# Probability matmuls in two halves of 256 queries, with the lead-in stage reordered

### What is the reference?

```python
x = x + 0.5 * ffn(layernorm(x))
x = x + attention(layernorm(x))     # softmax(q k^T / sqrt(8)) v, then out_w, out_b
x = x + 0.5 * ffn(layernorm(x))
# ffn(y) = (silu(y wg^T) * (y wu^T)) wd^T, weights int32 scaled by 1/127
```

### Which lines change?

Within a step, the probability matmuls of the step before are cut into two halves of 256 columns: one half is issued after the second of the four score pairs, the other where the whole block stood. The int32 weights are scaled ahead of the statistics of block 1, and the statistics of later blocks are taken one block at a time inside the loop. The attention weights are loaded by the sync queue and waited for two blocks later. Of batch 0, block 1 is stored in two parts, and group 0 waits only for its own rows. One more tile of maxima is taken inside the first stage, banks of the first two blocks alternate otherwise, and in the lead-in the order of projections, tiles and filling matmuls is another; the fillers are 384 columns wide for 256, and one is 512 wide. There are 24 for 20 warm-up matmuls.

```diff
-WARM_UP = 20
+WARM_UP = 24
-FILL = 256
-EARLY_MAX = {(5, 3): 0, (6, 0): 1, (6, 1): 2, (6, 2): 3, (6, 3): 4, (7, 0): 5, (7, 1): 6, (7, 2): 7, (7, 3): 8}
+FILL = 384
+EARLY_MAX = {(5, 2): 0, (5, 3): 1, (6, 0): 2, (6, 1): 3, (6, 2): 4, (6, 3): 5, (7, 0): 6, (7, 1): 7, (7, 2): 8, (7, 3): 9}
...
+def gate_pair(n, c):
+    return (3 * n + c) % 2 if n < 2 else c % 2
+
+def stored_by(b):
+    return 2 * BLOCK_STORES + STORES * b
...
+            def store_rows(n, lo, hi, sem_done):
+                for i, done in ((0, upper_done), (1, lower_done)):
+                    sp.wait_ge(done, 2 * n + 2)
+                    sp.dma_start(q_scr[0, i, lo // 2:hi // 2, n, :],
+                                 half_block(n, 0, i)[lo:hi].bitcast(F32)).then_inc(sem_done, 16)
+                    for copy in (i, HALVES)[:HALVES - i]:
+                        sp.dma_start(k_scr[0, copy, lo:hi, n * BLK:(n + 1) * BLK],
+                                     half_block(n, 1, i)[lo:hi].bitcast(F32)).then_inc(sem_done, 16)
...
-            store(0)
+            store_rows(0, 0, P, stored)
+            store_rows(1, 0, GROUP_ROWS, first_rows_stored)
             sp.wait_ge(stacks_set, 16 * 4)
             load_stacks(0)
+            store_rows(1, GROUP_ROWS, P, stored)
+            sp.wait_ge(stored, 16 * stored_by(0))
             store(1)
...
-            dve.wait_ge(x_loaded[1], 16)
-            link(block_stats(1))
-            variance(BT, KT, -1.0)
             dve.wait_ge(ffn_w_loaded, 16 * 3)
...
-            dve.wait_ge(x_loaded[2], 16)
-            for n in range(2, NBLK):
-                ins = block_stats(n)
-            link(ins)
-            variance(KT, TILES, -1.0)
-            dve.wait_ge(attn_w_loaded, 16 * 5)
+            dve.wait_ge(x_loaded[1], 16)
+            link(block_stats(1))
+            variance(BT, KT, -1.0)
             for n in range(NBLK):
...
+                if n < NBLK - 2:
+                    link(block_stats(n + 2))
+                    variance(BT * (n + 2), BT * (n + 3), -1.0)
...
-            def pv(u, g, c, s):
-                pe.wait_ge(exp_done, GH * (STEPS * u + s + 1))
-                if s == 0:
-                    if past(u):
+            def pv(u, g, c, s, part):
+
+                if part == 0:
+                    pe.wait_ge(exp_done, GH * (STEPS * u + s + 1))
+                    if s == 0 and past(u):
                         pe.wait_ge(o_copied, u)
+                cols = slice(part * UQ // 2, (part + 1) * UQ // 2)
                 for h in range(GH):
-                    mm = pe.matmul(ps_o[VW * h:VW * h + DH + 1, :], v_all[:, g // BG * KT + s, g % BG * GH + h, :],
-                                   probs[:, s % 2, h, :],
-                                   start=(s == 0), stop=(s == STEPS - 1))
-                mm.then_inc(pv_done, 1)
+                    mm = pe.matmul(ps_o[VW * h:VW * h + DH + 1, cols], v_all[:, g // BG * KT + s, g % BG * GH + h, :],
+                                   probs[:, s % 2, h, cols],
+                                   start=(s == 0 and part == 0), stop=(s == STEPS - 1 and part == 1))
+                if part == 1:
+                    mm.then_inc(pv_done, 1)
...
             for n in range(NBLK):
                 first_ffn(n)
+            pe.wait_ge(hid_done, CH * NBLK)
+            lead_max(len(EARLY_MAX))
             pe.wait_ge(v_copied, NBLK - 2)
             down(NBLK - 1, NBLK - 1)
+            lead_max(len(EARLY_MAX) + 1)
             transpose_xn(2, NBLK - 2)
...
+            lead_max(len(EARLY_MAX) + 2)
+            last_qk(NBLK - 2)
+            last_v(NBLK - 2)
+            lead_max(len(EARLY_MAX) + 3)
+            lead_max(len(EARLY_MAX) + 4)
+            transpose_xn(2, NBLK - 1)
+            pe.wait_ge(v_copied, NBLK - 1)
+            fill(BLK)
+            lead_max(len(EARLY_MAX) + 5)
+            last_qk(NBLK - 1)
+            lead_max(len(EARLY_MAX) + 6)
+            transpose_max(0, 0)
+            last_v(NBLK - 1)
+            lead_max(len(EARLY_MAX) + 7)
+            pe.wait_ge(v_copied, NBLK)
+            for i in range(len(EARLY_MAX) + 8, LEAD_TILES):
+                fill(FILL)
                 lead_max(i)
...
                             scores_b(u, c, half, s, k)
+                            if k == 1:
+                                pv_behind(u, g, c, s, 0)
...
-                        if s > 0:
-                            pv(u, g, c, s - 1)
...
+                        pv_behind(u, g, c, s, 1)
```

More of the change, by code:

```diff
@@ L57 @@
 STORES = 7
+BLOCK_STORES = 5
+GROUP_ROWS = GH * DH
 PART_BLKS = 6
-FILL = 256
-EARLY_MAX = {(5, 3): 0, (6, 0): 1, (6, 1): 2, (6, 2): 3, (6, 3): 4, (7, 0): 5, (7, 1): 6, (7, 2): 7, (7, 3): 8}
+FILL = 384
+EARLY_MAX = {(5, 2): 0, (5, 3): 1, (6, 0): 2, (6, 1): 3, (6, 2): 4, (6, 3): 5, (7, 0): 6, (7, 1): 7, (7, 2): 8, (7, 3): 9}
 LEAD_TILES = 2 * (STEPS + LEAD)
@@ L69 @@
 T_INDEX = {t: i for i, t in enumerate(T_ORDER)}
+V_ORDER = [(1, 0), (1, 1)]
+for _n in range(NBLK):
+    V_ORDER += [(2, _n - 1)] * (_n >= 1) + [(1, _n + 2)] * (_n < NBLK - 2)
+V_ORDER += [(2, NBLK - 1), (3, 0), (3, 1)]
+V_INDEX = {t: i for i, t in enumerate(V_ORDER)}
+def gate_pair(n, c):
+    return (3 * n + c) % 2 if n < 2 else c % 2
+def stored_by(b):
+    return 2 * BLOCK_STORES + STORES * b
 def third_blocked(u, s, k):
@@ L222, in macaron @@
         stored = sem("stored")
+        first_rows_stored = sem("first_rows_stored")
         qk_loaded = [sem(f"qk_loaded{i}") for i in range(NBUF)]
@@ L259, in _ @@
                                  wd_t.rearrange("(c p) d -> p c d", p=P)).then_inc(ffn_w_loaded, 16)
+            sp.dma_start(w_qkv[:, :], wqkv_t).then_inc(attn_w_loaded, 16)
+            sp.dma_start(w_out[:, :], wo_t).then_inc(attn_w_loaded, 16)
+            sp.dma_start(b_qk[:, :], qk_b).then_inc(attn_w_loaded, 16)
+            sp.dma_start(b_v[:, :], v_b.rearrange("(p o) -> p o", o=1)).then_inc(attn_w_loaded, 16)
+            sp.dma_start(b_out[:, :], out_b.rearrange("(o d) -> o d", o=1)
+                         .broadcast_to((P, DIM))).then_inc(attn_w_loaded, 16)
             sp.wait_ge(rows_set, 3)
@@ L292, in load_stacks @@
                 b, lo = g // BG, g % BG * GH * DH
-                sp.wait_ge(stored, 16 * STORES * (b + 1))
+                if g == 0:
+                    sp.wait_ge(first_rows_stored, 16 * BLOCK_STORES)
+                sp.wait_ge(stored, 16 * (BLOCK_STORES if g == 0 else stored_by(b)))
                 for j in range(2):
@@ L352, in _, with rstd_of @@
             pool.memset(consts[1], 0.0).then_inc(rows_set, 1)
-            def rstd_of(k, lo, hi):
+            def rstd_of(stage, n, lo, hi):
+                k = V_INDEX[stage, n]
                 pool.wait_ge(var_ready, k + 1)
@@ L359, in rstd_of @@
                                    ALU.pow).then_inc(rstd_ready, 1)
+                pool.wait_ge(rstd_ready, k + 1)
             def norm_block(n, dst, ready):
@@ L368, in first_norm @@
             def first_norm(n):
+                rstd_of(1, n, BT * n, BT * (n + 1))
                 if n >= 2:
@@ L373, in second_norm @@
             def second_norm(n):
-                k = 3 + n
-                rstd_of(k, BT * n, BT * (n + 1))
-                pool.wait_ge(rstd_ready, k + 1)
+                rstd_of(2, n, BT * n, BT * (n + 1))
                 if n >= 2:
@@ L387, in _ @@
             pool.wait_ge(rows_set, 3)
-            rstd_of(0, 0, BT)
-            pool.wait_ge(rstd_ready, 1)
             first_norm(0)
-            rstd_of(1, BT, KT)
-            pool.wait_ge(rstd_ready, 2)
             first_norm(1)
             pool.memset(v_all[:, :, :, DH:DH + 1], 1.0).then_inc(ones_set, 1)
-            rstd_of(2, KT, TILES)
-            pool.wait_ge(rstd_ready, 3)
             pool.wait_ge(attn_w_loaded, 16 * 5)
             for n in range(NBLK):
+                if n >= 1:
+                    second_norm(n - 1)
                 if n + 2 < NBLK:
                     first_norm(n + 2)
-                if n >= 1:
-                    second_norm(n - 1)
             second_norm(NBLK - 1)
-            rstd_of(3 + NBLK, 0, EARLY)
-            rstd_of(4 + NBLK, EARLY, TILES)
+            rstd_of(3, 0, 0, EARLY)
+            rstd_of(3, 1, EARLY, TILES)
         @block.scalar
         def _(act):
[L411 to L417, removed]
             def copy_xT(stage, n):
@@ L432, in split_upper @@
                 if n >= PART_BLKS:
-                    act.wait_ge(stored, 16 * STORES * ((n - PART_BLKS) // 2 + 1))
+                    act.wait_ge(first_rows_stored, 16 * BLOCK_STORES)
+                    act.wait_ge(stored, 16 * stored_by((n - PART_BLKS) // 2))
                 for t, done in ((0, q_done), (1, k_done)):
@@ L442, in copy_v @@
                          ps_o[:, :].rearrange("p (t h e) -> p t h e", t=BT, h=HEADS)).then_inc(v_copied, 1)
-            load_attention_weights()
             copy_xT(1, 0)
@@ L447, in _ @@
             for n in range(NBLK):
-                silu_chunk(n, 0, pairs[0][0])
```

(104 more changed lines are left out.)

### What does the profiler show before the change?

The page is one execution under the profiler, slowest core; times in us unless marked ns, Lnnn a source line. Parts: engine busy times, 40 slices in busy tenths (PEclk is TensorE's granted clock), DMA queues, the critical chain, the costliest instruction groups (busy, mean ns, idle before and its releaser), DMA issues.

```text
span 980.3 us, 13763 instructions
## 1 busy us (share of the span) xinstructions
PE 948.5 (97%) x5174; PEld 398.6 (41%) x5174; DVE 740.0 (75%) x944; ACT 615.9 (63%) x1157; POOL 64.2 (7%) x108
## 2 busy tenths in 40 slices
PE   6999999999999999999999999999999999989998
PEld 4665543333333333333333333333333333334665
DVE  4446765558888888888888888888888888825443
ACT  2344234547777777777777777777777777754321
POOL 4643300000000000000000000000000000001100
PEclk8999965559999999999999999999999999979999
DMA  5045220102010201011010101020110100000011
GB/s 135 22 137 164 87 108 23 22 1 45 2 44 1 44 3 45 15 31 33 12 44 2 45 1 44 2 45 6 40 25 20 44 2 2 2 1 1 22 33 32
DMA packets 16844, 34.07 MB, mean 35 GB/s; under 512 B 3068, under 2 KB 10236, under 8 KB 14732
## 3 DMA queue, kind: packets, MB, share of 16 engines
q1 hardware_dynamic: 16060, 32.88, 12.5%
q10 hardware_dynamic: 720, 0.33, 0.1%
HBM read 19.79 MB, written 12.58 MB: 33 GB/s over the span
## 4 chain that ended last, share of the span: by engine, by line
PE 92%; ACT 4%; DVE 2%; DMA 1%; issue 1%; SPq 0%; DVEq 0%
PE ps_o L876 27%; PE ps_a L847 27%; PE ps_b L865 14%; PE ps_o L764 4%; ACT probs L483 4%; PE ps_m L865 3%; PE ps_a L751 3%; PE ps_a L755 3%; PE ps_m L891 2%; PE ps_b L770 1%; PE ps_b L751 1%; PE ps_b L755 1%; DMA x<-x_in 1%; PE ps_m L747 1%; PE ps_a L953 1%; PE ps_o L775 1%
## 5 line engine op out<-in xcount | busy, mean ns | idle before, releaser
L578 DVE TENSOR_REDUCE nmax<-ps_a 128x1 f32<-128x1024 f32 x512 | 605.7, 1218 | 82.2 <-PE ps_a L847 79.1
L483 ACT ACTIVATE probs<-ps_b 128x512 f32<-128x512 f32 x803 | 447.6, 602 | 192.0 <-PE ps_b L865 181.0
L865 PE MATMUL ps_b<-q_stack,k_stack 35*128 35x512 f32 x803 | 362.5, 491 | 13.0 <-ACT probs L483 9.9
L847 PE MATMUL ps_a<-k_stack,q_stack 33*128 33x512 f32 x1024 | 369.1, 468 | 2.4 <-DVE nmax L578 2.4
L876 PE MATMUL ps_o<-probs,v_all 128*9 128x512 f32 x2048 | 284.8, 630 | 0.0
L847 PEld LDWEIGHTS ps_a<-k_stack,q_stack 33*128 33x128 f32 x1024 | 170.4, 195 | 274.0 <-DVE nmax L578 220.3
L865 PEld LDWEIGHTS ps_b<-q_stack,k_stack 35*128 35x128 f32 x803 | 142.1, 193 | 102.2 <-ACT probs L483 94.7
L483 ACT ACTIVATE probs<-ps_m 128x512 f32<-128x512 f32 x221 | 133.4, 604 | 23.2 <-PE ps_m L865 18.7
L865 PE MATMUL ps_m<-q_stack,k_stack 35*128 35x512 f32 x221 | 104.7, 474 | 0.5 <-ACT probs L483 0.5
L356 POOL TENSOR_SCALAR ln_b<-ln_a 128x4 f32<-128x4 f32 (+2 forms) x13 | 3.4, 260 | 852.7 <-DVE ln_a L529 852.7
L876 PEld LDWEIGHTS ps_o<-probs,v_all 128*9 128x9 f32 x2048 | 30.7, 89 | 61.2 <-issue 29.1
(11 more groups left out here) (67 smaller groups left out, 426.2 us busy)
## 6 DMA issues: line engine op xcount, KB each, us to landing
q_stack<-q_halves_scratch SPq DMA_DIRECT2D x64, 128.0 KB
k_stack<-k_halves_scratch SPq DMA_DIRECT2D x64, 128.0 KB
k_halves_scratch<-parts SPq DMA_DIRECT2D x12, 512.0 KB, 3.8
q_halves_scratch<-parts SPq DMA_DIRECT2D x16, 256.0 KB, 2.5
q_stack<-m_rows SPq DMA_DIRECT2D x128, 4.0 KB
out<-x SPq DMA_DIRECT2D x8, 256.0 KB, 2.3
x<-x_in SPq DMA_DIRECT2D x2, 256.0 KB, 6.1
w_qkv<-wqkv_t ACTq DMA_DIRECT2D x1, 192.0 KB, 3.2
```

The source lines that it names most:

```text
L483: act.activation(probs[:, s % 2, h, :], score_banks[scores[u, s, k][0]][:, :], ACT.Exp, scale=SCALE_QK).then_inc(exp_done, 1)
L578: dve.tensor_reduce(nmax[:, half, j, a, t:t + 1], (bank or ps_a[j])[:, :, :], AX.XY, ALU.max, negate=True).then_inc(max_done, 1)
L847: mm = pe.matmul((bank or ps_a[j])[:, kh, :], q_stack[rows, c, half, a, q0:q0 + P], k_stack[rows, c, a, kh * 512:(kh + 1) * 512], start=Tr ...
L865: pe.matmul(score_banks[bank][:, :], k_stack[rows, c, a, s * P:(s + 1) * P], q_stack[rows, c, half, a, :], start=True, stop=True).then_inc ...
```

### How fast was the old version?

| | |
|---|---|
| median of 3 runs | 973.26 us (972.18 to 986.43) |
| the profiled execution | 982.08 us, its span 980.3 us |
| PE busy | 948.5 us (97%) |
| VectorE (DVE) busy | 740.0 us (75%) |
| ScalarE (ACT) busy | 615.9 us (63%) |
| mean granted TensorE clock | 0.946 of full |

### What was expected?

The prediction took the PE queue, through the order of its work, to set the pace in the long middle stage. It summed 973 - 22 (halves) - 16 (clock) - 3 (earlier start) = 932 us, range 896 to 966 us.

### Faster or slower?

The edit saved 8.6% of the run time.

The changed kernel took 887.06 us (median of 4 runs, 886.59 to 887.41), against 972.72 us for the kernel before in the same comparison (965.28 to 986.43). The ratio is 0.914, with a 95% interval from 0.909 to 0.919. The forecast was 932 us with a range of 896 to 966, so the kernel came out faster than the range allowed. The kernel before differs from execution to execution with its clock: in the later comparisons its 21 executions took 970.7 us (mean clock 0.963) to 1035.4 us (0.876), while all four of the kernel after stood at 1.0.

A forecast was written before the change was run, and what follows sets the result against it.

The forecast's parts named there:

- The halves: Middle stage: two probability blocks of 256 queries let scores flow between them; net gain about 22 us.
- the earlier start: Before the middle stage: converting weights before 4.75 us of statistics and moving one tile of maxima forward, some 3 us.
- The mechanism of the halves: PE queue, middle stage: one 0.98 us probability block keeps new scores from ScalarE; a scores matmul then waits for a bank.
- The cost of a second start: Each step: 0.98 us against 2 x 0.43 of pure streaming, so 0.12 us more per step, 31 us over 256 steps.
- The wait saved in an ordinary step: Middle stage: some 0.1 to 0.2 us less wait per ordinary step, entered as 256 x 0.15.
- The wait saved in a step in which two banks are free: About two such steps in each of 32 half-groups: about 0.5 us saved in each, entered as 64 x 0.5.
- The deduction for VectorE's bound: Middle stage: VectorE busy 175.9 of 200 us, so at most 12% to gain; cuts the halves' net to about 22 us.
- The clock term: Some 85 us ran at half rate; wider fillers close gaps; about 30 us if the clock holds, entered as 16 us.
- The way to the slow side: Half-width block costs nearly a full one: 0.25 us more per step, clock falling, 1,030 us; slower by over 2%: 0.06.

### Why was the prediction wrong in size, and what the time is made of?

**Main cause.** The kernel went from 972.72 to 887.06 us mainly because the first half of the probability block now stands among the score pairs, so that ScalarE and VectorE are fed twice in a step. With both halves issued back to back at the end of the step, and the clock at full rate in both profiled executions, the span was 935.9 us against 885.3 us: 50.6 us of the 95.0 us between the profiled executions before and after come from the place of 256 columns. A unit (8 steps; the attention has 32 units) went from 22.59 to 21.09 us; it stayed at 22.64 us with the halves together and at 22.60 us with one whole block. VectorE is now busy 189.7 of 200 us.

**Second cause.** The granted clock stays at full. Before, it was at half rate from about 131 to 220 us, where a unit took 34.6 us for 22.59, and for some 10 us from 862 us on. The changed kernel with whole blocks took 972.34 us while the clock fell in the first step of the groups, and 940.61 us with the one gap of 0.68 us in that step filled by part of a filling matmul (one whose result nobody uses).

**The account.** The spans of the profiled executions differ by 95.0 us. 13.9 us are won before the attention groups start (the first score matmul for the exp stands at 137.31 before and at 123.41 us after). From there to the last copy of the attention output to `o_sb` it was 769.1 us before, 861.9 - 123.3 = 738.6 us with both halves together at full clock, and 687.9 us after. So within the groups 30.5 us go to the clock and 50.7 us to the place of the first half, and that makes up the sum. The medians differ by 85.7 us only: the profiled execution before took 982.08 us, 9.4 more than the median. In later comparisons the same kernel took 970.7 us at a mean clock of 0.963 and 981.9 to 984.8 us at 0.946, as in the profiled execution; so at the median it is most likely the share of the clock that is smaller.

**What failed.** The forecast of 932 us was 45 us too high. The halves were put at 22 us and gave 50.6; the clock was put at 16 us and gave 30.5; the earlier start was put at 3 us and gave 13.9 (all three between the profiled executions). Step by step:

- *The mechanism of the halves* (a whole block of 0.98 us starves ScalarE of scores, and scores then wait for a bank) was right. The wait of ScalarE for scores went from 127.2 us in 620 to 45.6 us in 540.
- *The cost of a second start*, estimated at 0.12 us a step, was right: 2 x 0.55 against 0.98 us. It is not a cost of narrow matmuls, since back to back they took 0.98 us too.
- *The wait saved in an ordinary step*, put at 0.1 to 0.2 us, was the term most mis-sized: 256 x 0.15 = 38 us were put down, and 77 came. The score part of a step, waits included, went from 1.62 us (2.60 less the block of 0.98) to 1.32 us: 0.30 us. Net of the start, a step is 0.18 us shorter.
- *The wait saved in a step in which two banks are free*, put at 0.5 us for 64 such steps (32 us), was mis-sized the other way. Such a step was 0.50 us longer than an ordinary one and is still 0.24 us longer, so about 0.25 us is saved, some 16 us in all.
- *A wait that the prediction did not have* came with the place of the first half: once a unit TensorE waits for ScalarE's copy of the old `ps_o`, 1.59 us from block to block for 1.21, some 12 us in all. The terms with their measured sizes, 256 x 0.30 + 64 x 0.25 - 31 - 12, give about 50 us, and 50.6 were measured. That the prediction's own terms come as near as 70 - 31 = 39 us is partly luck: the first was 38 us too low, the other two together 28 us too high.
- *The deduction for VectorE's bound* took away what was not lost. The terms gave 39 us, and the prediction cut that to 22 "less what VectorE's bound takes away", without working it out. Its own bound, 12% at most, is some 2.7 us of a unit of 22.59, and the measured gain of 1.5 us a unit lies well inside it. In the chain of waits from 500 to 523 us of the kernel after, VectorE does not stand at all.
- *The clock term*, 30 us if the clock holds, was right in size (30.5 us within the groups, the 10 us from 862 us on included). It was entered at 16 us for doubt, and the clock held in all four executions. The reason given, wider fillers, is half of it: wide fillers in the kernel before left the time at 986 us and the clock low, while narrow ones in the changed kernel took it to 1334.09 us. The wide fillers, the rest of the new lead-in and the filler in the first step are needed together if the clock is to hold in every execution.
- *The earlier start*, put at 3 us, was 13.9 us. The prediction counted the conversion of the weights against 4.75 us of statistics and one tile of maxima, and missed that the first gated product also stood behind the load of the last three quarters of x. That product started at 21.4 us and now starts at 14.4 us; by the transposes of block 4 the lead is 8.7 us (52.56 against 43.86 us). Something of the rest is half-rate time of the old lead-in, from 131 to 137 us.
- *The way to the slow side* was named as an issue cost of narrow matmuls, 1,030 us (0.25 us in each of 256 steps is 64 us, which on 973 would be 1,037). No run shows such a cost. The real danger is the clock: the halves alone in the kernel before took 1343.88 us, as the clock fell at 131 us and stayed at half until 1,257 us. With the gap of the first step open again, three executions took 887 to 888 us and three 1,328 to 1,336 us. The prediction took it for granted that the clock comes back after some 85 us, because it did so in the one trace at hand.

What stays open is why the clock returned at 220 us with whole blocks and so late with halves. At half rate both have TensorE busy all the time in the records (100% of 220 to 1,250 us with the halves). What differs is the block. Just before the clock rose there stood, in all three profiled executions that lost it early with whole blocks, a whole block and the transposes of `o_sb` (1.89 and 1.12 us in the kernel before). In the three profiled ones with halves it was a half block and a projection, in two of them with the transposes between, near the end of attention, where projections first come in. A half block and a projection at 1,241.66 us (1.04 and 2.08 us) left it at 0.50 all the same, and no run tests this, so it is a lead and not a cause. The Trainium skill ("TensorE: Matmul & The Clock Gate", Part 1) says that the default state is throttled and activity releases it. It names two levels, 1.2 and 2.4 GHz, and the clock columns here agree with 0.50 and 1.00. The release does not follow from what the records call busy: 1,030 us of it at 100% left the clock at 0.50, and the measurement decides. A whole block put behind the second pair was not tried either, so it isn't shown that the block must be cut at all; shown is that cutting without moving gives nothing.

### What carries over to other kernels?

Where one in-order queue feeds two engines, look at the longest run of its instructions that feeds neither, and put part of it between the feeding ones; compare it with the same pieces put back to back, to see that it is the place and not the size. Then look for what the moved piece itself must wait for: here it came too early for the copy of its bank, which costs some 12 us. Look at the clock column of the profile before believing a gain: test a change both where the clock holds and where it falls, and look at single executions, since with one gap of 0.68 us in the first step the same kernel took 887 us in three executions and about 1,330 us in three. When a bound is to be taken off an estimate, work out the bound; doubt belongs in the range, not in the sum.

### What did the hardware show that was not expected?

- A gap of 0.50 us (narrow fillers) or 0.68 us (first step) on TensorE stood just before the early fall of the clock in each of the three variants of the changed kernel that were profiled with such a fall, with TensorE busy for 3.3 to 3.5 us of the 4 us around.
- The gap does not decide it alone. With the 0.68 us left open, the clock fell in three of six executions with the halves apart, in two of four with the halves together and in four of four with whole blocks (by their mean clocks; one execution of each was profiled). And in the kernel before with the halves alone it fell at about 120.5 us with TensorE busy 3.98 us of the 4 us before and no gap in the records.
- Half rate can last: 82 to 92 us with whole blocks, over 1,100 us with halves, at the same 100% busy share.
- Sixteen matmuls of 256 columns in four column groups take as long (0.98 us) as eight of 512, if nothing stands between them.
